# Sums of wi's rows behind the first values, compact by-head keys, re-ordered loads and queues in a gated cross-attention and expert feed-forward kernel

## What was changed

- **Loads.** x(1) and x(2) stand ahead of the pack; the order is now x(0), keys, x(1), x(2), pack, value bias, wq, wv, mask of batch 0, mask of batch 1, wi(0), output bias, x(3), wi(1), wo, low-rank rows. The mask is two transfers with a semaphore each, wo is issued by SP.
- **Sums of wi's rows.** One call behind turn_x1(0), in four column strips of 32 with 256 columns of wi each, into 256 columns of one bank; queries(2) waits until ScalarE has read it. ScalarE copies four pieces of 3x256.
- **By-head keys.** km has 4 copies in place of 8 and kml 2 (a row strip's matmul reads only its own two heads), with masks of_four and of_two that are sums of parts of hm.
- **First maxima.** For units 0 and 1 the mask is multiplied with all 128 rows of bT, high and low, in two whole-array matmuls. bias_again is left for batch 1.
- **Orders.** On TensorE turn_x(1) and queries(1) stand ahead of all scores for the maxima, batch_values ahead of queries(0), scores_for_max(1) ahead of turn_max(0); output steps of feed-forward 0 stand between its hidden steps. The other engines' lists follow. lowrank_weight and lowrank_low stand in the first feed-forward, just ahead of split_queries(2).

```diff
-        km, kml = sb("km", [P, NB, KT, HT, SK], F32R), sb("kml", [P, NB, KT, HT, SK], F32R)
+        km, kml = sb("km", [P, NB, KT, HT // 2, SK], F32R), sb("kml", [P, NB, KT, 2, SK], F32R)
...
-        w_ps = [banks[1][1], banks[1][2]]
+        w_ps = banks[0][3][:, T:2 * T]
...
             load_x(0)
...
+            load_keys()
             load_x(1)
...
             load_x(2)
-            sp.dma_start(wob_b[:, :], wo_b.partition_broadcast(P)).then_inc(wob_in, DMA)
+            load_pack()
+            load_value_bias()
+            load_query_weights()
+            load_value_weights()
+            load_mask(0)
+            load_mask(1)
+            load_wi(0)
+            load_output_bias()
             load_x(3)
...
+            load_wi(1)
+            load_output_weights()
+            load_lowrank()
...
+                pool.tensor_tensor(of_four[:, :], hm[:, 0:HT // 2], hm[:, HT // 2:HT], ALU.add).then_inc(const_done, 1)
+                pool.wait_ge(const_done, 10)
+                pool.tensor_tensor(of_two[:, :], of_four[:, 0:2], of_four[:, 2:4], ALU.add).then_inc(const_done, 1)
...
             def keys_high(b):
-                for g in range(KT):
-                    pool.wait_ge(kh_done, g + 1)
-                    keys_by_head(km[:, b, g, :, :], kh[:, g, b, :]).then_inc(km_done, 1)
+                pool.wait_ge(kh_done, KT)
+                keys_by_head(km[:, b, :, :, :], kh[:, :, b, :], of_four[:, :], HT // 2).then_inc(km_done, 1)
...
             rstd_x(0)
+            rstd_x(1)
             keys_high(0)
-            rstd_x(1)
             keys_low(0)
             keys_low(1)
+            keys_high(1)
             rstd_x(2)
...
-            def weight_sums(c):
+            def weight_sums():
                 act.wait_ge(lb_in, DMA)
-                act.wait_ge(w_full, c + 1)
-                act.activation(lb_raw[R_W:R_B, c * 512:(c + 1) * 512], w_ps[c][R_W:R_B, :], ACT.Copy, scale=-1.0).then_inc(w_row, 1)
+                act.wait_ge(w_full, 1)
+                for i in range(PT):
+                    act.activation(lb_raw[R_W:R_B, i * T:(i + 1) * T], w_ps[i * PR:i * PR + TERMS, :], ACT.Copy, scale=-1.0).then_inc(w_row, 1)
...
+            hot_heads()
+            normalize_x(0)
+            split_x(0)
             tanh_gates()
...
+            keys_high(0)
+            normalize_x(1)
             queries_weight_high()
...
+            split_x(1)
             keys_high(1)
...
             bias_high(0, early_cols)
+            bias_high(1, later_cols)
             split_queries(0)
...
             split_x1(0)
+            bias_again(1, later_cols)
+            weight_sums()
             wo_high(0)
-            split_x(2)
             wo_high(1)
+            lowrank_weight()
             split_queries(2)
...
-            def weight_sums(c):
+            def weight_sums():
                 pe.wait_ge(clear_done, 4)
-                if c == 0:
-                    pe.wait_ge(kl_done, KT)
+                pT_done.wait(pe, 0)
                 for k in range(KT):
                     pe.wait_ge(wi_in[k], DMA)
-                    last = pe.matmul(w_ps[c][3 * PR:P, :], ones32[:, :], wi_raw[:, k, c * 512:(c + 1) * 512], start=k == 0, stop=k == KT - 1)
+                    for i in range(PT):
+                        last = pe.matmul(w_ps[i * PR:(i + 1) * PR, :], ones32[:, :], wi_raw[:, k, i * T:(i + 1) * T], start=k == 0, stop=k == KT - 1)
                 last.then_inc(w_full, 1)
...
-                    for a, mask in ((0, bT), (1, bT2)):
-                        r = slice(a * SK, (a + 1) * SK)
-                        pe.matmul(smax_ps(u, NT * t + a)[:, :], mask[r, cols(u, t)], both[r, 0, :].unsqueeze(1).to_broadcast([SK, HT, SK]),
+                    for a in range(2):
+                        r = slice(0, P) if u < PARTS else slice(a * SK, (a + 1) * SK)
+                        mask = bT2 if u >= PARTS and a == 1 else bT
+                        pe.matmul(smax_ps(u, NT * t + a)[:, :], mask[r, cols(u, t)], both[r, 0, :].unsqueeze(1).to_broadcast([r.stop - r.start, HT, SK]),
...
             keys(0)
             keys(1)
             turn_x(0)
+            gate_means()
+            turn_x(1)
             batch_values()
             queries(0)
-            weight_sums(0)
+            queries(1)
             scores_for_max(0, 0, 1)
-            turn_x(1)
-            weight_sums(1)
-            queries(1)
+            scores_for_max(1, 0, 1)
             turn_max(0)
-            score_bias(0, 2, 0)
-            scores_for_max(1, 0)
-            score_bias(0, 3, 1)
-            scores_for_max(1, 1)
+            score_bias(0, 2, 0, 3, 1)
...
             turn_x1(0)
-            hidden_base(0, 0)
+            weight_sums()
             gate(0, 0, 1)
-            hidden_base(0, 2)
+            hidden_base(0, 0, 2)
             queries(2)
             hidden_base(0, 4)
             turn_lowrank(0)
-            scores_for_max(2, 0, 1)
+            scores_for_max(2, 0)
             hidden_lowrank(0, 0)
             hidden(0, 1)
             hidden_lowrank(0, 2)
             hidden(0, 3)
+            scores_for_max(2, 1)
             hidden_lowrank(0, 4)
-            hidden(0, 5, 6, 7)
+            hidden(0, 5)
+            output(0, 0, 0, 1)
+            hidden(0, 6)
+            output(0, 0, 2, 3)
+            hidden(0, 7)
+            score_bias(2, 2, 0)
+            turn_x1(1)
             turn_max(2)
...
             statistics_x(0)
+            statistics_x(1)
+            statistics_x(2)
+            split_x(0)
+            values_bias()
             gate_weight()
             queries_weight_low()
...
+            split_x(1)
+            values_out()
+            bias_low(0, early_cols)
             keys_low(0)
             keys_low(1)
...
             split_queries(0)
...
             maxima(0, 0)
...
+            split_queries(1)
             maxima(0, 1, 2, 3)
...
             maxima(1, 0, 1, 2, 3)
-            lowrank_low()
...
             routing(0)
+            lowrank_low()
             split_queries(2)
```

More of the change, by code:

```diff
@@ L276, in _ @@
+            load_wi(1)
+            load_output_weights()
+            load_lowrank()
+            store(0, 0)
+            store(0, 1)
+            store(1, 0)
+            store(1, 1)
+            store(2, 0)
+            store(2, 1)
+            store(3, 0)
+            store(3, 1)
             sp.wait_ge(y_out, U * NT * DMA)
@@ L821, in _ @@
             keep_warm(0, 0, 7)
-            gate_means()
             keys(0)
@@ L878, in _ @@
             less_maxima(2)
-            output(0, 0, 4, 5, 6, 7)
-            output(0, 1, 0, 1)
+            gate(1, 1)
+            output(0, 0, 6, 7)
+            output(0, 1, 0, 1, 2, 3, 4, 5)
+            values(2)
+            denominators(2)
+            turn_context(2)
+            output(0, 1, 6, 7)
             turn_lowrank(1)
-            output(0, 1, 2, 3)
-            denominators(2)
-            values(2)
-            output(0, 1, 4, 5, 6, 7)
             turn_sums(2)
-            turn_context(2)
-            hidden_base(1, 0, 2)
             turn_x(3)
-            hidden_base(1, 4)
+            hidden_base(1, 0, 2, 4)
             hidden_lowrank(1, 0)
@@ L896, in _ @@
             hidden_lowrank(1, 4)
-            hidden(1, 5, 6, 7)
+            hidden(1, 5)
             output(1, 0, 0, 1)
             scores_for_max(3, 0, 1)
-            output(1, 0, 2, 3, 4, 5)
+            hidden(1, 6, 7)
             turn_x1(2)
-            output(1, 0, 6, 7)
+            output(1, 0, 2, 3)
             turn_max(3)
-            score_bias(3, 2, 0)
+            score_bias(3, 2, 0, 3)
             gate(2, 0)
-            score_bias(3, 3, 1)
-            gate(2, 1)
+            score_bias(3, 1)
             scores(3, 0)
@@ L910, in _ @@
             less_maxima(3)
-            output(1, 1, 0, 1, 2, 3, 4, 5, 6, 7)
+            gate(2, 1)
+            output(1, 0, 4, 5, 6, 7)
+            output(1, 1, 0, 1, 2, 3)
             values(3)
             denominators(3)
-            hidden_base(2, 0)
+            output(1, 1, 4, 5, 6, 7)
+            turn_context(3)
             turn_sums(3)
             turn_lowrank(2)
-            turn_context(3)
-            hidden_base(2, 2, 4)
+            hidden_base(2, 0, 2, 4)
             hidden_lowrank(2, 0)
+            turn_x1(3)
             hidden(2, 1)
-            turn_x1(3)
             hidden_lowrank(2, 2)
@@ L938, in _ @@
             hidden(3, 3)
+            output(2, 1, 4, 5)
             hidden_lowrank(3, 4)
@@ L1151, in _ @@
             routing(0)
+            lowrank_low()
             split_queries(2)
-            maxima(2, 0, 1, 2, 3)
-            hiddens(0, 0, 1, 2, 3)
+            maxima(2, 0)
+            hiddens(0, 0)
+            maxima(2, 1)
+            hiddens(0, 1)
+            maxima(2, 2, 3)
+            hiddens(0, 2, 3)
             split_x1(1)
             routing(1)
+            sums_out(2)
             output(0, 0)
-            sums_out(2)
             output(0, 1)
@@ L1176, in _ @@
```

(3 more changed lines are left out.)

152 lines of the change are left out of this document (71 added, 81 removed).

## The computation

```python
x = x + tanh(g_xattn) * attention(layernorm(x), ctx)     # 16 heads of 16, mask added as (1 - m) * -10000
n = layernorm(x)
top1 = argmax(softmax(n @ gate_W.T + gate_b))            # 8 experts
base = n @ wi_W.T + wi_b                                  # 256 -> 1024
inter = relu(base + (n @ lora_A[top1].T) @ lora_B[top1].T)  # rank 4
x = x + tanh(g_ffn) * (inter @ wo_W.T + wo_b)            # 1024 -> 256
```

## Baseline

| | |
|---|---|
| median of 3 runs | 122.16 us (121.72 to 122.62) |
| the profiled execution | 122.56 us; span of its slowest core, core 7, 120.8 us |
| spans of the cores 0 to 7 | 118.9, 115.8, 118.9, 116.3, 118.5, 118.9, 119.4, 120.8 |
| mean granted clock of the cores 0 to 7 | 0.969, 0.971, 0.971, 0.985, 0.971, 0.968, 0.955, 0.955 |
| busy on core 7 | TensorE 109.1 us (90%), VectorE 70.0, ScalarE 46.3, GpSimd 41.4 |
| transfers | 6.27 MB; x 4 x 256 KB, wi 2 x 512, wo 1024, low-rank rows 408, keys with wk 384, wq, wv and mask 256 each, value bias and output bias 128 each, pack 47 |

### One profiled run, no edit

How to read it: one execution, slowest core, us unless ns; L and a number is a source line. 1 busy time by engine, 2 the same in 40 slices (tenths; PEclk the granted TensorE clock), 3 DMA queues, 4 the chain that set the end, 5 groups by cost and what they waited for, 6 DMA issues and landing times.

```text
span 120.8 us, 2491 instructions; the slowest of 8 cores (115.8 to 120.8 us)
## 1 busy us (share of the span) xinstructions
PE 109.1 (90%) x983; PEld 92.7 (77%) x983; DVE 70.0 (58%) x189; ACT 46.3 (38%) x85; POOL 41.4 (34%) x91
## 2 busy tenths in 40 slices
PE   5678549999999499999999999999999999999991
PEld 4376414476665399798997999998979999999990
DVE  5435991969949847485282292793705774705411
ACT  4047850885782930433252115503531331024100
POOL 7716890399940795460400014004000280000000
PEclk9999995999999855999999999999999999999998
DMA  3998994007100000000001010001001000011011
GB/s 85 202 291 139 228 220 141 22 8 266 81 0 5 3 0 0 0 5 0 0 5 43 0 43 5 0 0 38 11 0 43 3 5 0 0 43 39 4 49 43
DMA packets 3224, 6.27 MB, mean 52 GB/s; under 512 B 486, under 2 KB 1766, under 8 KB 3084
## 3 DMA queue, kind: packets, MB, share of 16 engines
q1 hardware_dynamic: 3068, 5.05, 16.5%
q10 hardware_dynamic: 144, 1.05, 2.4%
HBM read 5.05 MB, written 1.05 MB: 50 GB/s over the span
## 4 chain that ended last, share of the span: by engine, by line
PE 79%; DMA 10%; SPq 4%; DVE 3%; ACT 1%; issue 1%; DVEq 0%
DMA wi_raw<-wiT 10%; PE ps L786 7%; PE ps L814 7%; PE ps L787 6%; PE ps L788 6%; PE ps L816 6%; PE ps L815 6%; PE ps L678 4%; PE ps L796 3%; PE ps L711 3%; PE ps L602 3%; PE ps L722 3%; PE ps L689 3%; PE ps L653 3%; PE ps L607 2%; PE ps L669 2%
## 5 line engine op out<-in xcount | busy, mean ns | idle before, releaser
L786 PE MATMUL ps<-x1h,wi 128*128 128x256 f32 x64 | 19.4, 303 | 1.7 <-DVE x1l L1077 1.7
L814 PE MATMUL ps<-wo,hh 128*128 128x256 f32 x64 | 18.5, 289 | 0.0
L787 PE MATMUL ps<-x1l,wi 128*128 128x256 f32 x64 | 18.4, 288 | 0.0
L788 PE MATMUL ps<-x1h,wi 128*128 128x256 f32 x64 | 18.4, 288 | 0.0
L816 PE MATMUL ps<-wo,hl 128*128 128x256 f32 x64 | 18.0, 281 | 0.0
L815 PE MATMUL ps<-wo,hh 128*128 128x256 f32 x64 | 18.0, 281 | 0.0
L512 ACT ACTIVATE hh<-ps 128x512 fp32r<-128x512 f32 x16 | 9.5, 599 | 13.1 <-PE ps L796 13.0
L786 PEld LDWEIGHTS ps<-x1h,wi 128*128 128x128 f32 x64 | 12.6, 197 | 2.4 <-DVE x1l L1077 2.0
L1111 DVE SCALAR_TENSOR_TENSOR hl<-ps,hh 128x512 fp32r<-128x512 f32 x16 | 10.6, 687 | 5.0 <-ACT hh L512 4.8
L814 PEld LDWEIGHTS ps<-wo,hh 128*128 128x128 f32 x64 | 12.1, 188 | 0.9 <-issue 0.4
L787 PEld LDWEIGHTS ps<-x1l,wi 128*128 128x128 f32 x64 | 12.7, 198 | 0.0
(11 more groups left out here) (142 smaller groups left out, 245.7 us busy)
## 6 DMA issues: line engine op xcount, KB each, us to landing
xt<-x SPq DMA_DIRECT2D x4, 256.0 KB, 10.3
wi_raw<-wiT SPq DMA_DIRECT2D x2, 512.0 KB, 11.4
wo_raw<-woT ACTq DMA_DIRECT2D x1, 1024.0 KB, 5.4
y<-x SPq DMA_DIRECT2D x8, 128.0 KB, 1.7
lb_raw<-lowT SPq DMA_DIRECT2D x1, 408.0 KB
kb_raw<-kbundle SPq DMA_DIRECT2D x1, 384.0 KB, 5.1
wq_raw<-wqT SPq DMA_DIRECT2D x1, 256.0 KB, 5.9
wv_raw<-wvT SPq DMA_DIRECT2D x1, 256.0 KB, 6.7
```

The source lines that it names most:

```text
L786: pe.matmul(out, wi[:, 0, k, c], x1h[:, f % 2, k, :], start=k == 0, stop=False)
L787: pe.matmul(out, wi[:, 0, k, c], x1l[:, f % 2, k, :], start=False, stop=False)
L788: pe.matmul(out, wi[:, 1, k, c], x1h[:, f % 2, k, :], start=False, stop=False)
L814: pe.matmul(o, hh[:, i, c], wo[:, i, 0, :], start=i == 0, stop=False)
```

## Forecast, written ahead of the run

TensorE was taken as the bound, full from 52 to 110 us, with two holes before. 122.16 less 8.35 (5.5 from the head, the rest clock kept), plus 0.2, gives 114.0; 1.7 of half clock makes 115.7, range 113.2 to 119.0.

## Timing with the edit

Change in run time: -3.9%.

The changed kernel takes 117.48 us (median of 4 runs, 116.68 to 117.93) against 122.34 for the kernel before on the same chip; the ratio is 0.9614 (0.951 to 0.9717), so 4.9 us or 4% are gained. The forecast was 115.7 us with a range of 113.2 to 119.0. The profiled execution took 117.44 us, its slowest core (5) spans 115.7, against 120.8 before.

What follows compares the result with a forecast made beforehand.

Steps and rivals of the forecast that it cites:

- a full clock behind the second hole: TensorE's 1.75 us wait for x1l before the first feed-forward, filled by the sums, no longer drops the clock; part of 8.35.
- The landing of wv: Head: value weights land at about 12.2 us, by an equal sum of bytes in the load queue, and batch_values follows.
- The head's clock: One fall to half clock from about 12 us, a little over 3 us long, over batch_values and queries(0): costs 1.7 us.
- full-clock rival: Clock stays full on all eight cores, the head included: 114.0 us, chance 0.24.
- Whole masks: First maxima: bias matmuls become serial, 0.2 us a tile for four tiles, hidden behind VectorE; 0.8 us if uncovered.
- Compact keys ... which only clears its queue: By-head keys in the head: some 5 us less GpSimd work, counted as no gain in time.
- the sign given (later than 43): Around the first feed-forward: the prediction is wrong in the middle if lowrank_low ends later than 43 us.
- The rival that it falls all the same: Second hole still drops the clock, TensorE's work there takes 3.05 us more: 117.1 alone, 118.7 with the head's; chance 0.18.
- no order waits: Feed-forwards: new orders cost 0, plus 0.2 us for a lone scores tile; rival that they wait: 117.7 us, chance 0.07.
- Late value weights: Head: wv lands at 20.8 us and delays batch_values and all behind it: 124.3 us, chance 0.04.
- side-by-side strips: Rival before the first gate: the sums' strips don't run side by side, 1.95 us on the path: 117.65 us, chance 0.05.
- shared reads: Rival in the head: GpSimd's keys slow VectorE's bias_low, 1.7 us ahead of scores_for_max(0): 117.2 us, chance 0.08.

Runs made afterwards that it cites:

- Experiment 6: Changed kernel with 14 idle matmuls in its head, plus half masks for units 0 and 1 and bias_again(0) back on ScalarE: 115.46 us, ratio 0.9466.
- experiment 5: Changed kernel with 14 idle matmuls in its head, but km and kml as 8 copies again: 121.13 us, ratio 0.9939.
- experiment 4: Kernel before with only the sums moved behind turn_x1(0): 122.65 us; also x(2) loaded ahead of wi: 119.58; also 12 idle matmuls ahead of queries(1): 119.05.
- experiment 2: Changed kernel, sums moved ahead of values(0): 118.17 us; same with 14 idle matmuls in the head: 118.46; that with the emptied hole filled by idle matmuls: 116.12.

## Looking back

### Why the prediction held, and where it missed

The total lay inside the range, 1.8 us above the forecast. The two mechanisms that it counts on, an earlier head and a full clock behind the second hole, are in the trace; of what carries the head, one link was priced at nothing and is worth the most. The forecast's path and the trace, with the forecast's 1.7 us of half clock added from queries on (core 5, us):

| | forecast | measured | over |
|---|---|---|---|
| value weights in | 12.2 | 13.2 | 1.0 |
| first scores for the maxima | 18.5 | 19.75 | 1.25 |
| turn_max(0) ends | 23.6 | 24.66 | 1.1 |
| first less_maxima ends | 26.1 | 26.94 | 0.8 |
| first gate matmul | 38.2 | 38.83 | 0.6 |
| first hidden_lowrank | 44.15 | 44.94 | 0.8 |
| span | 114.3 | 115.7 | 1.4 |
| time of the runs | 115.7 | 117.5 | 1.8 |

- **Where the 1.8 us are.** 0.8 are there at the first hidden_lowrank, 0.6 come in the dense part, and 0.4 lie outside the span: the forecast took 1.4 us between span and time (122.16, a median, less 120.8, a profiled execution), while its own first paragraph has 1.8 for one execution, and 1.7 to 1.8 it is.
- **The landing of wv: mis-sized, by 1.0 us.** The step "I take 12.2, an equal sum of bytes" set the bytes alone against core 1's best wait of before. In the trace wv was in at 13.2. This is nearly the whole of the head's error. Over the eight cores it landed at 11.6 to 13.2 (7.6 to 9.2 us behind its issue), so 12.2 is within what the cores show, but the metric is the slowest of them, and core 5, the slowest, is the one on which wv came last.
- **The head's clock: right in place and in price, wrong in length.** It was to last "a little over 3 us"; on core 5 it lasted from about 12.3 to 19.2. Removing it gave 1.8 us against the 1.7 forecast, so the agreement is in part luck: from the start of batch_values to turn_max(0) it is 10.76 us with the fall and 8.49 without, 2.3 less, and in that run batch_values starts 0.4 later, behind the idle matmuls. TensorE's work alone would give some 2.7 (18 matmuls of queries at 0.09 more and batch_values 1.05), of which some 0.3 goes into the wait of queries(1) for VectorE (L667 at 16.24). The full-clock rival, 114.0, was too low by 1.7 when it was made to happen: 0.6 of it is there at hidden_lowrank (43.07 for 42.45), as batch_values started at 13.63 for 12.5, and the rest is the dense part (last but one point) and the time outside the span.
- **Whole masks: the price missed, the cover held.** One tile follows the other at 1.09 us (20.73, 21.82, 22.92 in the head), 0.66 of it the mask's two matmuls, 0.42 more than by halves; the forecast had 0.2. The forecast had TensorE waiting for VectorE ahead of turn_max(0); in the trace it does not wait there, its own tiles fill that time. Experiment 6 shows that the cover was just enough.
- **"Compact keys ... which only clears its queue": wrong, the largest miss.** GpSimd's queue was treated as cover, and it is a link: keys, then rstd_x(2), then normalize_x(2), then maxima_rows(0), each in order on its engine. The compact keys are worth 5.4 us with the new order at full clock (experiment 5). That the sum came out all the same is luck: they are part of the change, so their price is in the result without being in the working. A reader who had left them out on the strength of that sentence would have lost most of the gain.
- **The sums' passes and the hole.** 1.07 us for 16, and 0.79 us of hole left, against 0.95 to 1.0 and 0.8. From 36 to 44 us ScalarE and VectorE run in the order laid out. lowrank_low ends at 44.8, 0.7 behind 42.4 plus 1.7 of clock: by the letter of the sign given (later than 43) the middle would be wrong, but that sign left out the 1.7 us which the forecast itself counts, and the delay is the head's. The first scores for the maxima, at 19.75, lie outside their window (15.5 to 18) too, by wv and the clock. The half-us wait is 0.33 for qh and 0.20 for loraB.
- **The clock behind the second hole: kept, as forecast.** From 34 to 50 us it is 1.00 on all eight cores, against 0.79 to 0.89 on seven before, and the matmuls of queries(2) step at 0.12 us on all eight. The rival that it falls all the same (0.18) was excluded. What a fall costs depends on the core, nothing on one of the eight and 1.5 to 3.0 us on the others.
- **The feed-forwards: no order waits, but the dense part is 0.6 us longer than said.** From the first L837 to the end of the span it takes 70.8 us after and 69.3 before; with the 0.67 of the tile that is owed this makes +0.8, forecast +0.2. The lone tile's changes of the array's mode are not all of it:

```profile
46.80 0.28 PE L837 MATMUL ps<-ucT,loraB 102*128 102x256 f32 x1
47.02 0.51 PE L693 MATMUL ps<-both,bT 64*128 64x512 f32 x2
47.36 0.40 PE L698 MATMUL ps<-km,qh 64*128 64x256 f32 x4
47.69 0.39 PE L837 MATMUL ps<-ucT,loraB 102*128 102x256 f32 x1
```

 The step from 46.80 to 47.02 is 0.22 in place of 0.12, and the same behind it: 0.2 for both changes of the array's mode, as taken. The Trainium skill (TensorEngine Tiling (Array Packing), Key Properties) says that a change of mode drains TensorE; these rows show 0.1 us at each change, less than a whole matmul. Of the other 0.6, some 0.2 go with the new orders and some 0.3 do not: with the old orders in the changed kernel this stretch takes 69.7 us, with the second tile done ahead of it, against 69.3 to 69.5 before. Where these 0.3 come from stays open.
- **Late value weights, side-by-side strips, shared reads.** None occurred: wv was in well before the 18.7 us at which the gain would have ended, L638 took 1.07 us, bias_low (L1025) took 0.69 on core 5.

### What to carry to other kernels

A short hole ahead of dense TensorE work costs itself and then, on most cores, the clock (1.75 to 1.8 us of hole cost up to 3.0 us more here): put work that is due anyway into it, and where there is none, idle matmuls (the best kernels here, 115.5 to 115.7 us, are the change with 14 of them in its head). Size them to the hole (the 14 held the next real work up by up to 0.8 us on the slowest core) and put them into the first hole of a thin stretch, since once the clock was down (experiment 4) they held real work up. Before you call an engine's shorter queue free, follow what stands behind the shortened work in that queue, and behind its consumer in the next one: here that chain of four steps in two queues was worth 5.4 us, against some 3.5 for the new place of the sums, which the change was read as being about. Moving work out of a wait was worth nothing where the next load in the queue (here x(2)) ended later than what was moved. And where one load sets the start of everything, as wv does on the slowest core of the changed kernel, forecast its landing on the slowest core and not on a good one.

### What the hardware showed unasked

The granted-clock rows can miss a fall. In the changed kernel core 1's row for 12 to 19 us reads 1.00, and so does core 4's, while queries(0) runs at 0.21 us a matmul there too. The row by stage of core 1 (stretch, length, busy, clock, DMA share, GB/s), and its timeline:

```profile
12.00:19.00 7.00, 7.00 (x33) 1.00 0.97 334
```

```profile
15.04 0.41 PE L667 MATMUL ps<-xh,wq 128*128 128x256 f32 x1
15.26 0.41 PE L668 MATMUL ps<-xl,wq 128*128 128x256 f32 x1
```

The step from one matmul's start to the next is the surer sign: 0.21 us for 256 columns at half rate, 0.12 at full. The Trainium skill (TensorE: Matmul & The Clock Gate, "Wait — 56ns, not 53.3ns?") has it that start to start is the columns divided by 1.2 GHz while the clock is down, and divided by 2.4 GHz plus some 2.5 ns otherwise. Worked out from that, an estimate, it is 0.213 us for 256 columns at half rate, as the trace has it, and 0.109 at full rate, a little under the trace's 0.12. By this sign, too, no core of the changed kernel has a fall behind the second hole. The stretches ahead of the falls were not idle for long: 1.8 us before the gate in experiment 2, and in the head of the changed kernel several waits of 0.6 to 2 us with transposes between them.
